# A four-layer graph kernel: search tile 0 takes its norm rows last, index work moves ahead of a split, the second neighbour panel is written out, and a border is reordered

## The chip, the cores and the metric

The kernel runs on one core of one Trainium2 chip. The time is that of one execution on the device, in microseconds, from the first to the last instruction with what the launch puts around them. Three executions of the kernel before took 1617.01, 1620.44 and 1622.06 us; the median is 1620.44. One further execution was profiled.

## The reference, cut to what matters

There are N = 4096 nodes with D = 128 features and one dense 4096 x 4096 adjacency matrix in float32, which every layer multiplies with. Layer 0 has the neighbour search that the change is about:

```
z = leaky_relu(lap_mul(A, x) @ W1 + b1, 0.1)
d2 = sq[:, None] + sq[None, :] - 2 z @ z.T        # sq = row sums of z * z
S = exp(-sqrt(max(d2, 0) + 1e-10) / 2), kept for the 4 nearest of each row, 0 elsewhere
out = lap_mul(S + A, x) @ W2 + b2                  # lap_mul(A, x) = d * (A @ (d * x)), d = 1 / sqrt(row sums)
x = layernorm(x + out)
```

Layer 1 is two graph convolutions relu(A @ (h W) + b), layer 2 a hyperbolic one, layer 3 a normalised one, each with a layernorm of x plus its output. Six products with A are needed after the row sums.

## The kernel before, in words

**Tiling.** A is laid out as `at[panel][piece]`: 4 panels of 1024 output rows (`PANELS`), each of 16 pieces (`PIECES`) of 1 MB. A piece holds two 128 x 1024 tiles. SP streams pieces into a ring of 8 buffers (`raw`); a buffer is given back through the semaphore `raw_free` once PE has used it. `product` (from L1202) multiplies a piece into the panel's accumulator in PSUM in one of two ways. A **whole** piece is one float32 product (L1218). A **split** piece is three float32r products: ACT copies it rounded into `high` (L499, 4 buffers), DVE subtracts that into `low` (L761), and PE multiplies high by xh and xl (L1227) and low by xh (L1233). The tables `WHOLE` (L84) and `WHOLE_FIRST` say which pieces of a stage's later panels and of its first panel are whole. In the neighbour stage, KNN, these are pieces 0 to 8 in later panels and 0 to 5 (`FIRST_SPLIT`) in the first.

**Stages.** SUMS and SMOOTH come first (row sums, first product of A, z). Then the search: for each of 32 tiles of 128 rows PE computes 8 banks of 512 scores as z times z transposed minus half the norms. Per bank it is one matmul of the norm rows h with ones, which opens the accumulation (L1405, four at a time, each on 32 partitions), and three products of the high and low parts of z (L1409 to L1411). ACT evicts two banks at a time (L704), DVE takes the maxima of 64 chunks of each row and finds the best four (L1108 and following), SP stores the scores, and POOL fetches the best chunks back (L448), in which DVE finds the four neighbours (`find`, L1126). The last tile, 31, is searched whole on DVE (L1135, L1137). After 8 tiles the rows of one panel are known, and a chain called NEAR follows in numbered steps: 0 distances and indices, 1 root and exponential on ACT, 3 sum of the weights, 4 root on ACT, 6 x times the new degree factor (L886; waits for `xr`, loaded by ACT in step 0 once `xr_used` has given it back), 7 ACT's DMAs of that product into `scaled_rows` and into xh, 8 its low part xl (L766, L768). Three of the four NEAR chains run inside the tile loop. The fourth runs at the first two pieces of the first KNN panel.

**KNN.** While A is multiplied, POOL gathers the neighbours' rows: 128 indirect DMAs (L472), 32 for a panel, 8 for each of the 4 neighbours, after all rows are stored. Finishing steps of a panel run within the next one, "step q of the old panel at piece t of the new", as `ends_with` (L365) and `BORDER` (L91) say; between KNN panels it is step t - 3 at piece t. Of a KNN panel, DVE weighs and adds the gathered rows in steps 0 to 3 (L907, L909: the picks), PE adds them to the accumulator in step 4 (L1199), ACT reads it in step 5 (L527), PE multiplies by W2 in step 6 (L1180), DVE adds and takes the variances in step 8 (L921 to L776), ACT the root and DVE the normalisation in step 9 (L788), and in step 10 DVE makes the low part of the new x, ACT sends it to DRAM and into xh (L520, L524). On each engine a panel is a list: for every piece t first the engine's work on it (on PE last), then the steps due at t. So a step that waits holds up everything behind it on that engine.

**Borders.** In the first panel of GCN1 the first four pieces are still in place (`kept`), 4 to 7 are split, 8 to 11 whole, 12 to 15 split. The last needs x of the last KNN panel: PE waits for x_ready and x_moved at every fourth piece of a first panel.

**Loops.** The first panel of each stage is written out; the three later ones are one hardware loop per engine, with semaphore targets as expressions in p (`split_count`).

Of the kernel before, what the change touches and what calls it, by code (L numbers as in the profile page):

```python
# [16 lines left out]
PANELS = 4  # L17
PW = N // PANELS
KT = PW // P
# [50 lines left out]
for p, at_piece in ((3, 1), (2, 7), (1, 14)):  # L70
    for i, steps in enumerate(((1,), (3,), (5,), (6, 7), (8, 9), (10, 11))):
# [10 lines left out]

GROUP = 32
WHOLE = {KNN: tuple(range(9)), GCN1: (), GCN2: (4, 5, 8, 11), HYPER: (4, 5, 8, 11), NORMED: (6, 7, 8)}  # L84
WHOLE_FIRST = {KNN: tuple(range(FIRST_SPLIT)), GCN1: (8, 9, 10, 11), GCN2: (), HYPER: (4, 5, 8, 10),
               NORMED: (4, 5, 9, 10, 11)}

# [1 line left out]


BORDER = {  # L91
    KNN: {"pe": {6: (4,), 7: (6,)}, "act": {0: (0,), 7: (5,), 8: (9, 10)}, "dve": {0: (0, 1, 2), 5: (3,), 8: (8, 9, 10)}},
    GCN2: {"pe": {1: (2,), 5: (6,), 6: (8,)}, "act": {0: (0, 1, 5), 6: (6, 7, 8), 7: (9,), 8: (10, 11), 9: (12, 13)},
           "dve": {0: (4, 5), 6: (6, 7), 7: (9, 10), 8: (11,), 9: (12, 13)}},
    HYPER: {"pe": {1: (2,), 5: (6,)}, "act": {0: (0, 1, 4, 5, 6), 6: (7,), 7: (8,), 8: (9, 10, 11)},
            "dve": {0: (4, 5, 6), 6: (7,), 7: (8,), 8: (9, 10, 11)}},
}


def is_first(p):  # L100

    return isinstance(p, int) and p == 0


def whole(s, p):

    return WHOLE_FIRST[s] if is_first(p) else WHOLE[s]


# [29 lines left out]
def build(nc, at, x, w01, b01, w02, b02, w11, b11, w12, b12, w2, w3, out):  # L139
# [8 lines left out]
    with ctx:  # L148
# [121 lines left out]
        def flag(name):  # L270

            if name not in S:
                S[name] = sem(name)
            return S[name]
# [71 lines left out]
        def split_count(s, p, q):  # L346

            def among(r, i, ts):
                return sum(t not in whole(r, i) and not kept(r, i, t) for t in ts)

            every, upto = range(PIECES), range(q + 1)
            n = len(SPLIT) + sum(among(r, i, every) for r in range(KNN, s) for i in range(PANELS))
            if is_first(p):
                return n + among(s, 0, upto)
            return p * among(s, 1, every) + (n + among(s, 0, every) - among(s, 1, every) + among(s, 1, upto))

        def evictions(s, p):

# [3 lines left out]

            return PANELS - p

        def ends_with(s, done, t, engine):  # L365

            if done == NEAR:
                return range(4 * t, 4 * t + 4) if t < 4 else ()
            if s == done == KNN:
                return (t - 3,) if t >= 3 else ()  # L370
            if s != done and done in BORDER:
                return BORDER[done][engine].get(t, ())
            return (t,)
# [106 lines left out]
        def _(act):  # L480
# [195 lines left out]
            def panel(s, p, done, dp):  # L676
                for q in range(PIECES):
                    if not kept(s, p, q) and q not in whole(s, p):
                        high_part(s, p, q)
                    for step in ends_with(s, done, q, "act"):  # L680
                        finish(done, dp, step)

            for p in range(PANELS):
# [24 lines left out]
                        finish(NEAR, p - 1, step)  # L708

            panel(KNN, 0, NEAR, 3)  # L710
            with act.Fori(1, PANELS) as p:
                panel(KNN, p, KNN, p - 1)
            for s in range(GCN1, NORMED + 1):
                panel(s, 0, s - 1, 3)
# [9 lines left out]
        def _(dve):  # L724
# [75 lines left out]
            def finish(s, p, q):  # L800
# [48 lines left out]
                if s == NEAR:  # L849
# [28 lines left out]
                    if q == 6:  # L878
                        dve.wait_ge(flag("near_roots"), p + 1)
                        dve.reciprocal(part(d2_col, place(s, p), KT), c[:, 0, :]).then_inc(flag("d2_col_up"), 1)  # L880
                        dve.wait_ge(flag("d2_col_up"), p + 1)
                        dve.wait_ge(xr_in, 16 * xr_count(NEAR, p))

                        dve.wait_ge(rows_stored, 16 + 16 * p)
                        dve.wait_ge(x_moved[KNN], 16 + 16 * p)
                        TT(rows(t0[:, :]), rows(xr[:, :]), bc(part(d2_col, place(s, p), KT)), ALU.mult)\  # L886
                            .then_inc(flag("near_dx"), 1)
                    if q == 8:
                        dve.wait_ge(flag("near_dx"), p + 1)
                        rest_of_x(KNN, place(s, p), p, t0)  # L890
                        dve.sem_inc(xr_used, 1)

                if s == KNN:
                    if q == 0:
# [174 lines left out]
            def panel(s, p, done, dp):  # L1069
                for q in range(PIECES):  # L1070
                    if q not in whole(s, p) and not kept(s, p, q):
                        low_part(s, p, q)
                    for step in ends_with(s, done, q, "dve"):
                        finish(done, dp, step)

            add_ends = {LAST_SUMMED[0]: ((0, 5), (0, 0), (0, 2)), LAST_SUMMED[0] + 2: ((0, 3),),
# [63 lines left out]
            for tile in range(TILES):  # L1140
                p, k = tile // KT, tile % KT
                if tile == TILES - 1:
                    find(tile - 2)
                    find_in_row(tile)
                else:
                    pick_chunks(tile)
                    if tile >= 2:
                        find(tile - 2)
                if p > 0:
                    for step in {1: (0,), 4: (3,), 6: (6,), 7: (8,)}.get(k, ()):  # L1150
                        finish(NEAR, p - 1, step)
            find(TILES - 2)
            panel(KNN, 0, NEAR, 3)
            with dve.Fori(1, PANELS) as p:
                panel(KNN, p, KNN, p - 1)
            for s in range(GCN1, NORMED + 1):
                panel(s, 0, s - 1, 3)
# [7 lines left out]
        def _(pe):  # L1165
            mm = pe.matmul

            def chunk(t, i):
                return t[:, i * BANK:(i + 1) * BANK]
# [166 lines left out]

            def panel(s, p, done, dp):
                for q in range(PIECES):
                    for step in ends_with(s, done, q, "pe"):
                        finish(done, dp, step)  # L1340
                    product(s, p, q)

# [47 lines left out]
                finish(SMOOTH, 0, q)  # L1390


            pe.wait_ge(flag("h_up"), PANELS)
            pe.wait_ge(flag("z_low"), PANELS)
            pe.wait_ge(flag("sq_col_up"), PANELS)
            with pe.Fori(0, PANELS) as p:
                for k in range(KT):

                    pe.wait_ge(flag("staged"), 2 * (KT * p + k + 1))
                    for i in range(8):  # L1400
                        if i % 4 == 0:

                            pe.wait_ge(flag("scores_out"), 4 * (KT * p + k) + (i + 3) // CH + 1)
                            for g in range(4):
                                mm(chunk(ps, i + g), ones_r[g * GROUP:(g + 1) * GROUP, :],  # L1405
                                   h_rows[g * GROUP:(g + 1) * GROUP, (i + g) * BANK:(i + g + 1) * BANK],
                                   start=True, stop=False)
                        dst = chunk(ps, i)
                        mm(dst, z_tile_h[k % 2][:, :], chunk(zh, i), start=False, stop=False)  # L1409
                        mm(dst, z_tile_h[k % 2][:, :], chunk(zl, i), start=False, stop=False)  # L1410
                        last = mm(dst, z_tile_l[k % 2][:, :], chunk(zh, i), start=False, stop=True)  # L1411
                        if i % CH == CH - 1:
                            last.then_inc(flag("scores_up"), 1)


            pe.wait_ge(flag("scores_out"), 4 + 4 * N // P)
            panel(KNN, 0, NEAR, 3)
            with pe.Fori(1, PANELS) as p:
                panel(KNN, p, KNN, p - 1)
            for s in range(GCN1, NORMED + 1):  # L1420
                panel(s, 0, s - 1, 3)
# [28 lines left out]
```

## Time and profile before

| what | value |
|---|---|
| profiled execution | 1621.05 us |
| its span, first to last instruction | 1619.2 us |
| PE busy (matmul), share of the span | 1486.0 us, 92% |
| DVE busy | 1211.2 us, 75% |
| ACT busy | 740.0 us, 46% |
| POOL busy | 292.8 us, 18% |
| mean granted clock of PE | 0.978 |
| DMA | 529.53 MB, 327 GB/s |
| search (L1405 to L1411) | from 346 to 567 us of the span |
| first, second, third, fourth KNN panel | from 568, 624, 690, 747 us |
| GCN1's first panel | from 804 us |

Busy time of PE is that of pipelined matmuls whose ends are modelled. The clock is a share of 2.4 GHz; 0.50 is 1.2 GHz. "idle before" in a timeline names the engine's idle time ahead of an instruction and what ended it; a "q" after an engine is its queue of DMA issues.

### The profile page before, as it was taken

How to read it: one execution, taken by the hardware profiler on the slowest of the kernel's cores; microseconds unless marked ns; L12 is line 12 of the kernel's file. 1: busy time of each engine (PE TensorE's matmuls, PEld its weight loads, DVE VectorE, ACT ScalarE, POOL GpSimd, SP SyncE). 2: the span in 40 equal slices, each digit the busy share in tenths (PEclk: the TensorE clock that was granted, in tenths of full speed). 3: DMA queues.
4: the chain of work that ended last, by engine and by line, in shares of the span. 5: the costliest groups of instructions: out<-in, count | busy, mean ns of one | idle time of the engine just before them, and what ended most of it. 6: DMA issues, size and time to landing. Idle time of an engine off the chain costs nothing.

```text
span 1619.2 us, 17747 instructions
## 1 busy us (share of the span) xinstructions
PE 1486.0 (92%) x5928; PEld 1032.2 (64%) x5928; DVE 1211.2 (75%) x1520; ACT 740.0 (46%) x564; POOL 292.8 (18%) x326
## 2 busy tenths in 40 slices
PE   0659999979999989799999999999999999999996
PEld 0324456746666645555668888877777677767775
DVE  6888748738999983646777785787867888787776
ACT  0000035636666641321337675766646667464443
POOL 0000000006666537877400000000000000000000
PEclk9979999979999999899999999999999999999999
DMA  9997777838898889799789997999979899699992
GB/s 384 420 401 292 293 286 258 306 129 324 343 365 341 351 296 399 273 368 388 256 332 354 370 365 273 375 353 361 377 271 365 326 351 349 255 367 353 346 376 89
DMA packets 84561, 529.53 MB, mean 327 GB/s; under 512 B 12512, under 2 KB 17632, under 8 KB 29856
## 3 DMA queue, kind: packets, MB, share of 16 engines
q1 hardware_dynamic: 61488, 480.28, 76.3%
q10 hardware_dynamic: 14960, 36.18, 5.8%
q0 software_dynamic: 8064, 12.47, 2.6%
q8 instruction: 25, 0.41, 0.1%
q14 instruction: 24, 0.20, 0.0%
HBM read 440.80 MB, written 75.50 MB: 319 GB/s over the span
## 4 chain that ended last, share of the span: by engine, by line
PE 64%; DVE 17%; issue 6%; DMA 4%; POOL 3%; ACT 2%; DVEq 0%; ACTq 0%; SPq 0%; POOLq 0%
PE ps L1227 22%; PE ps L1233 11%; PE ps L1218 11%; PE ps L1256 5%; DVE a_sum L749 3%; PE ps L1409 3%; DVE low L761 2%; POOL gathered L472 2%; PE ps L1411 2%; PE ps L1410 2%; DMA raw<-at 2%; PE ps L1180 2%; DVE chunk_max L1108 2%; DVE low L756 2%; DMA t<-score_rows,chunk_row 1%
## 5 line engine op out<-in xcount | busy, mean ns | idle before, releaser
L761 DVE TENSOR_TENSOR low<-raw,high 128x2048 fp32r<-128x2048 f32 x225 | 505.6, 2288 | 155.1 <-ACT high L499 152.5
L499 ACT ACTIVATE high<-raw 128x2048 fp32r<-128x2048 f32 x225 | 422.6, 1909 | 129.8 <-PE ps L1233 61.3
L1227 PE MATMUL ps<-high,xh 128*128 128x512 f32 x964 | 309.9, 403 | 13.6 <-ACT high L499 8.8
L1227 PE MATMUL ps<-high,xl 128*128 128x512 f32 x964 | 298.2, 391 | 0.0
L1218 PE MATMUL ps<-raw,xh 128*128 128x512 f32 x632 | 278.2, 594 | 1.1 <-ACT scores L704 1.1
L1233 PE MATMUL ps<-low,xh 128*128 128x512 f32 x964 | 260.0, 392 | 8.1 <-DVE low L761 8.1
L1227 PEld LDWEIGHTS ps<-high,xh 128*128 128x128 f32 x964 | 179.3, 189 | 63.7 <-issue 17.3
L1233 PEld LDWEIGHTS ps<-low,xh 128*128 128x128 f32 x964 | 180.7, 188 | 49.9 <-DVE low L761 12.6
L1218 PEld LDWEIGHTS ps<-raw,xh 128*128 128x128 f32 x632 | 119.6, 191 | 138.7 <-issue 135.3
L1227 PEld LDWEIGHTS ps<-high,xl 128*128 128x128 f32 x964 | 181.6, 188 | 38.5
L704 ACT ACTIVATE scores<-ps 128x1024 f32<-128x1024 f32 x128 | 128.8, 1026 | 87.3 <-PE ps L1411 64.4
L472 POOL DMA_INDIRECT gathered<-scaled_rows,near_i x128 | 154.5, 1207 | 61.6 <-issue 60.1
L1108 DVE TENSOR_REDUCE chunk_max<-scores 128x64 f32<-128x4096 f32 x31 | 136.8, 4413 | 20.5 <-ACT scores L704 20.1
L448 POOL DMA_INDIRECT t<-score_rows,chunk_row x124 | 120.0, 968 | 71.7 <-issue 35.0
L749 DVE TENSOR_TENSOR a_sum<-a_sum,raw 128x2048 f32<-128x2048 f32 x52 | 119.2, 2292 | 12.6 <-DMA raw<-at 9.8
L1409 PE MATMUL ps<-xh,z_tile_h 128*128 128x512 f32 x256 | 108.6, 424 | 0.0
L1411 PE MATMUL ps<-xh,z_tile_l 128*128 128x512 f32 x256 | 101.6, 397 | 0.0
L1410 PE MATMUL ps<-xl,z_tile_h 128*128 128x512 f32 x256 | 101.5, 396 | 0.0
L1256 PE MATMUL ps<-raw,xh 128*128 128x512 f32 x216 | 98.6, 614 | 0.9 <-PE ps L1280 0.9
L527 ACT ACTIVATE t<-ps 128x1024 f32 (+1 forms) x16 | 16.4, 1027 | 164.0 <-PE ps L1199 130.8
L756 DVE TENSOR_TENSOR low<-raw,high 128x2048 fp32r<-128x2048 f32 x25 | 56.5, 2287 | 37.7 <-ACT high L508 37.7
L1192 PE MATMUL ps<-ones,a_sum 128*128 128x1 f32 x64 | 12.5, 326 | 72.3 <-DVE a_sum L804 72.3
(192 smaller groups left out, 1272.2 us busy)
## 6 DMA issues: line engine op xcount, KB each, us to landing
raw<-at SPq DMA_DIRECT2D x388, 1024.0 KB, 6.6
score_rows<-scores SPq DMA_DIRECT2D x31, 2048.0 KB, 6.7
xh<-t ACTq DMA_DIRECT2D x24, 512.0 KB, 7.7
raw_held<-at SPq DMA_DIRECT2D x8, 1024.0 KB, 13.2
xr<-x_in ACTq DMA_DIRECT2D x12, 512.0 KB, 8.8
x_after<-t ACTq DMA_DIRECT2D x12, 512.0 KB, 6.8
xr<-x_after ACTq DMA_DIRECT2D x12, 512.0 KB, 7.9
scaled_rows<-t ACTq DMA_DIRECT2D x4, 512.0 KB, 6.9
```

Of the source, the lines that this page charges most:

```text
L472: pool.indirect_dma_start(out=gathered[:, k, n, :], out_offset=None, in_=scaled_rows[:, :], in_offset=bass.IndirectOffsetOnAxis(ap=near_i[ ...
L499: act.activation(high[:, q % HI], raw[:, slot_of(s, q)], ACT.Copy).then_inc(hi_ready, 1)
L749: ins = TT(a_sum[:, p % 2], a_sum[:, p % 2], buffer(n), ALU.add)
L761: TT(low[:, slot], raw[:, slot], high[:, q % HI].bitcast(F32), ALU.subtract).then_inc(lo_ready, 1)
L1108: dve.tensor_reduce(out=chunk_max[:, i, :], in_=scores[i][:, :].rearrange("p (c d) -> p c d", d=CHUNK), op=ALU.max, axis=AX.X).then_inc(fl ...
L1218: last = mm(acc(p, i * BANK, BANK), xf[b][:, at_tile + j, :], chunk(raw[:, slot, j], i), start=(q, j) == (0, 0), stop=False)
L1227: mm(acc(p, i * BANK, BANK), x_part[:, at_tile + j, :], chunk(high[:, q % HI, j], i), start=(q, j) == (0, 0) and x_part is xh[b], stop=False)
L1233: last = mm(acc(p, i * BANK, BANK), xh[b][:, at_tile + j, :], chunk(low[:, slot, j], i), start=False, stop=(q, j) == (PIECES - 1, JT - 1) ...
L1256: last = mm(acc(p, i * BANK, BANK, SMOOTH), x_tile, chunk(buffer(n)[:, j], i), start=(q, j) == (0, 0), stop=(q, j) == (PIECES - 1, JT - 1))
L1409: mm(dst, z_tile_h[k % 2][:, :], chunk(zh, i), start=False, stop=False)
L1410: mm(dst, z_tile_h[k % 2][:, :], chunk(zl, i), start=False, stop=False)
L1411: last = mm(dst, z_tile_l[k % 2][:, :], chunk(zh, i), start=False, stop=True)
```

## The change

Five edits:

- PE's first search tile: the three products of the first four banks open the accumulation, and only then PE waits for `h_up` and `sq_col_up`, adds the four h matmuls and closes; the same for the second four banks. Two banks' worth of evictions are signalled at once (`scores_up` by 2).
- At the end of the search DVE finds tile 30, then does NEAR steps 0 and 3 of the last panel, step 8 of the panel before, and step 6 of the last, all ahead of the KNN panel. Step 8 of the last comes behind low part 6. `xr_used` is signalled in step 6 and no longer in step 8. ACT does step 7, the DMAs, behind high part 6 (`BEHIND_SEARCH`).
- The second KNN panel is written out; the loop has two panels left. Its whole pieces are 0, 1 and 5 to 11 (`WHOLE_SECOND`), nine as before, and the first panel's steps stand in it as `BEHIND_FIRST` says: on DVE 0 to 3 at pieces 1, 3, 4, 5 and 8 to 10 at 15; on PE 4 and 6 at 10 and 12; on ACT 0, 5, and 9 and 10 at 5, 10 and 15.
- At the border from KNN to GCN1 step 4 goes from piece 6 to 4 and step 6 from 7 to 5 on PE, step 5 from 7 to 5 and 9 and 10 from 8 to 7 on ACT; on DVE the four picks are all at piece 0, step 8 at 6, and 9 and 10 at 7.
- `split_count` and `ends_with` follow.

```diff
+WHOLE_SECOND = (0, 1, 5, 6, 7, 8, 9, 10, 11)
...
-    KNN: {"pe": {6: (4,), 7: (6,)}, "act": {0: (0,), 7: (5,), 8: (9, 10)}, "dve": {0: (0, 1, 2), 5: (3,), 8: (8, 9, 10)}},
+    KNN: {"pe": {4: (4,), 5: (6,)}, "act": {0: (0,), 5: (5,), 7: (9, 10)}, "dve": {0: (0, 1, 2, 3), 6: (8,), 7: (9, 10)}},
...
+BEHIND_SEARCH = {"pe": {}, "act": {0: (0, 1, 4), FIRST_SPLIT: (7,)}, "dve": {FIRST_SPLIT: (8,)}}
+BEHIND_FIRST = {"pe": {10: (4,), 12: (6,)}, "act": {5: (0,), 10: (5,), 15: (9, 10)},
+                "dve": {1: (0,), 3: (1,), 4: (2,), 5: (3,), 15: (8, 9, 10)}}
...
 def whole(s, p):
 
+    if s == KNN and isinstance(p, int) and p == 1:
+        return WHOLE_SECOND
     return WHOLE_FIRST[s] if is_first(p) else WHOLE[s]
...
-            return p * among(s, 1, every) + (n + among(s, 0, every) - among(s, 1, every) + among(s, 1, upto))
+            like = p if isinstance(p, int) else PANELS - 1
+            return p * among(s, like, every) + (n + among(s, 0, every) - among(s, like, every) + among(s, like, upto))
...
             if done == NEAR:
-                return range(4 * t, 4 * t + 4) if t < 4 else ()
+                return BEHIND_SEARCH[engine].get(t, ())
+            if s == done == KNN and is_first(dp):
+                return BEHIND_FIRST[engine].get(t, ())
             if s == done == KNN:
                 return (t - 3,) if t >= 3 else ()
...
             panel(KNN, 0, NEAR, 3)
-            with act.Fori(1, PANELS) as p:
+            panel(KNN, 1, KNN, 0)
+            with act.Fori(2, PANELS) as p:
                 panel(KNN, p, KNN, p - 1)
...
                         TT(rows(t0[:, :]), rows(xr[:, :]), bc(part(d2_col, place(s, p), KT)), ALU.mult)\
                             .then_inc(flag("near_dx"), 1)
+                        dve.wait_ge(flag("near_dx"), p + 1)
+                        dve.sem_inc(xr_used, 1)
                     if q == 8:
-                        dve.wait_ge(flag("near_dx"), p + 1)
                         rest_of_x(KNN, place(s, p), p, t0)
-                        dve.sem_inc(xr_used, 1)
...
                 if p > 0:
                     for step in {1: (0,), 4: (3,), 6: (6,), 7: (8,)}.get(k, ()):
-                        finish(NEAR, p - 1, step)
+                        if tile < TILES - 1:
+                            finish(NEAR, p - 1, step)
             find(TILES - 2)
+            finish(NEAR, 3, 0)
+            finish(NEAR, 3, 3)
+            finish(NEAR, 2, 8)
+            finish(NEAR, 3, 6)
             panel(KNN, 0, NEAR, 3)
-            with dve.Fori(1, PANELS) as p:
+            panel(KNN, 1, KNN, 0)
+            with dve.Fori(2, PANELS) as p:
                 panel(KNN, p, KNN, p - 1)
...
-            pe.wait_ge(flag("h_up"), PANELS)
+            def add_h(i, **kw):
+
+                for g in range(4):
+                    last = mm(chunk(ps, i + g), ones_r[g * GROUP:(g + 1) * GROUP, :],
+                              h_rows[g * GROUP:(g + 1) * GROUP, (i + g) * BANK:(i + g + 1) * BANK], **kw)
+                return last
+
+            def add_products(i, k, start=False, stop=False):
+
+                mm(chunk(ps, i), z_tile_h[k % 2][:, :], chunk(zh, i), start=start, stop=False)
+                mm(chunk(ps, i), z_tile_h[k % 2][:, :], chunk(zl, i), start=False, stop=False)
+                return mm(chunk(ps, i), z_tile_l[k % 2][:, :], chunk(zh, i), start=False, stop=stop)
+
+            def score_tile(p, k):
...
             pe.wait_ge(flag("z_low"), PANELS)
-            pe.wait_ge(flag("sq_col_up"), PANELS)
-            with pe.Fori(0, PANELS) as p:
+            pe.wait_ge(flag("staged"), 2)
+            for i in range(8):
+                add_products(i, 0, start=True)
+                if i % 4 == 3:
+                    pe.wait_ge(flag("h_up"), PANELS)
+                    pe.wait_ge(flag("sq_col_up"), PANELS)
+                    add_h(i - 3, start=False, stop=True).then_inc(flag("scores_up"), 2)
+            for k in range(1, KT):
+                score_tile(0, k)
+            with pe.Fori(1, PANELS) as p:
                 for k in range(KT):
...
+                    score_tile(p, k)
```

`score_tile` holds what the loop's body held. The first eight tiles are now written out on PE and the loop has three passes.

## Rows read from the trace of the kernel before

**Rows 1.** Timeline of the search's start: start us, us, engine, line, operation [idle before].

```profile
335.70 0.30 POOL L457 CAST z_tile_l<-xl 128x128 fp32r<-128x128 f32 x1
...
338.24 3.41 PE L1192 MATMUL ps<-ones,t 128*128 128x1 f32 x16
...
346.44 0.80 PE L1405 MATMUL ps<-h_rows,ones_r 32*128 32x512 f32 x4 [4.78 <-DVE h_rows L847]
...
351.48 0.51 PE L1405 MATMUL ps<-h_rows,ones_r 32*128 32x512 f32 x4
...
354.91 0.50 PE L1405 MATMUL ps<-h_rows,ones_r 32*128 32x512 f32 x4
```

**Rows 2.** Windows: stretch, length, busy us by engine, PEclk, DMA share, GB/s.

```profile
333.00:350.00 17.00, 10.55 (x31) 7.38 (x32) 4.49 (x4) 2.71 (x4) 1.01 (x4) 0.50 0.00 1
...
568.50:624.00 55.50, 50.80 (x169) 33.58 (x170) 44.45 (x54) 22.07 (x15) 27.59 (x20) 0.94 0.88 331
624.00:690.00 66.00, 57.28 (x189) 34.80 (x189) 32.39 (x62) 14.07 (x9) 52.28 (x46) 0.92 0.85 320
690.00:747.00 57.00, 54.26 (x190) 32.68 (x189) 35.60 (x78) 14.08 (x9) 44.84 (x38) 1.00 0.98 370
```

**Rows 3.** Timeline of the search's end: DVE four rows, ACT two, PE one.

```profile
577.13 4.42 DVE L1137 FIND_INDEX8 top_at<-top_v,scores 128x8 uint32<-128x4096 f32 x1
...
581.47 0.67 DVE L766 TENSOR_SCALAR x_cut<-t 128x1024 uint32<-128x1024 uint32 x1
...
587.15 0.17 DVE L877 TENSOR_TENSOR c<-c,a_rows 128x8 f32<-128x8 f32 x1
...
589.59 1.23 DVE L886 TENSOR_TENSOR t<-xr,d_col 128x1024 f32<-128x1024 f32 x1 [1.00 <-DMA xr<-x_in]
...
590.85 0.38 ACTq L570 DMA_DIRECT2D scaled_rows<-t  x1
...
592.05 7.31 ACT L499 ACTIVATE high<-raw 128x2048 fp32r<-128x2048 f32 x4 [3.70 <-issue]
...
594.01 1.22 PE L1227 MATMUL ps<-high,xh 128*128 128x512 f32 x2 [4.70 <-ACT high L499]
```

**Rows 4.** Timeline of the gathers (POOL), the first pick (DVE), step 4 (PE).

```profile
598.07 1.23 POOL L472 DMA_INDIRECT gathered<-scaled_rows,near_i  x1 [21.97 <-issue]
...
615.85 2.41 POOL L472 DMA_INDIRECT gathered<-scaled_rows,near_i  x1 [0.30 <-issue]
...
646.38 0.94 POOL L472 DMA_INDIRECT gathered<-scaled_rows,near_i  x1 [0.30 <-issue]
...
790.01 2.21 POOL L472 DMA_INDIRECT gathered<-scaled_rows,near_i  x1 [0.30 <-issue]
...
620.86 1.66 DVE L907 TENSOR_SCALAR t<-gathered,near_s 128x128 f32<-128x128 f32 x8 [3.42 <-DMA gathered<-scaled_rows,near_i]
...
654.70 3.78 PE L1199 MATMUL ps<-ident,t 128*128 128x128 f32 x16 [6.68 <-DVEq L915]
```

**Rows 5.** Chain that ended last, inside panels: start us, us, what.

```profile
690.03 24.03 PE ps L1218 x56
...
747.11 24.03 PE ps L1218 x56
...
855.00 1.81 PE ps L1227 x8
856.82 0.91 PE ps L1233 x4
```

**Rows 6.** Border panel: timeline of DVE and ACT, then two of the chain.

```profile
826.83 1.23 DVE L921 TENSOR_TENSOR xr<-xr,b_bc 128x1024 f32<-128x1024 f32 x1 [6.04 <-PE ps L1180]
...
836.57 1.20 ACTq L524 DMA_DIRECT2D xh<-t  x1
...
843.26 3.30 issue
846.56 2.08 PE ps L1227 x8
```

More of the change, by code:

```diff
@@ L363, in smooth_ended, with ends_with @@
             return PANELS - p
-        def ends_with(s, done, t, engine):
+        def ends_with(s, done, dp, t, engine):
             if done == NEAR:
-                return range(4 * t, 4 * t + 4) if t < 4 else ()
+                return BEHIND_SEARCH[engine].get(t, ())
+            if s == done == KNN and is_first(dp):
+                return BEHIND_FIRST[engine].get(t, ())
             if s == done == KNN:
@@ L679, in panel @@
                         high_part(s, p, q)
-                    for step in ends_with(s, done, q, "act"):
+                    for step in ends_with(s, done, dp, q, "act"):
                         finish(done, dp, step)
@@ L1072, in panel @@
                         low_part(s, p, q)
-                    for step in ends_with(s, done, q, "dve"):
+                    for step in ends_with(s, done, dp, q, "dve"):
                         finish(done, dp, step)
@@ L1338, in panel @@
                 for q in range(PIECES):
-                    for step in ends_with(s, done, q, "pe"):
+                    for step in ends_with(s, done, dp, q, "pe"):
                         finish(done, dp, step)
@@ L1390, in _ @@
                 finish(SMOOTH, 0, q)
-            pe.wait_ge(flag("h_up"), PANELS)
-            pe.wait_ge(flag("z_low"), PANELS)
-            pe.wait_ge(flag("sq_col_up"), PANELS)
-            with pe.Fori(0, PANELS) as p:
-                for k in range(KT):
[L1399 to L1413, printed above, removed]
@@ new lines, in score_tile @@
+            def score_tile(p, k):
+                pe.wait_ge(flag("staged"), 2 * (KT * p + k + 1))
+                for i in range(8):
+                    if i % 4 == 0:
+                        pe.wait_ge(flag("scores_out"), 4 * (KT * p + k) + (i + 3) // CH + 1)
+                        add_h(i, start=True, stop=False)
+                    last = add_products(i, k, stop=True)
+                    if i % CH == CH - 1:
+                        last.then_inc(flag("scores_up"), 1)
+            pe.wait_ge(flag("z_low"), PANELS)
@@ new lines, in _ @@
+            pe.wait_ge(flag("staged"), 2)
+            for i in range(8):
+                add_products(i, 0, start=True)
[6 more added lines that the diff above has]
+            with pe.Fori(1, PANELS) as p:
+                for k in range(KT):
+                    score_tile(p, k)
@@ L1416, in _ @@
             pe.wait_ge(flag("scores_out"), 4 + 4 * N // P)
             panel(KNN, 0, NEAR, 3)
-            with pe.Fori(1, PANELS) as p:
+            panel(KNN, 1, KNN, 0)
+            with pe.Fori(2, PANELS) as p:
                 panel(KNN, p, KNN, p - 1)
```

## The prediction

> **What bounds the kernel now.** I read the page first, then the windows by panel, then the timelines of single engines around the four edited places, and last the chain. The reader is to see that this is a PE-paced kernel with holes. In the loop panels of the neighbour stage a whole piece costs PE 24.03 / 7 = 3.43 us and a split piece 1.81 + 0.91 = 2.72 us [rows 5]. A panel of 9 whole, 7 split, step 4 and step 6 (1.8 each) should thus take 30.9 + 19.0 + 3.6 = 53.5 us. The third panel takes 57 us, the second 66, and the first, which has 6 whole and 10 split (20.6 + 27.2 = 47.8) takes 55.5 [rows 2]. The excess is waits: 4.70 us in the first for the high part of piece 6 [rows 3], 6.7 us in the second for the picks [rows 4], and after either the clock stands near half for a while (0.94 and 0.92 over the panel, 1.00 in the third) [rows 2]. Two smaller holes: 4.78 us ahead of search tile 0 [rows 1], 3.30 us in the border panel [rows 6].
>
> **Search start.** PE ends the norms at 338.24 + 3.41 = 341.65, waits for h_rows until 346.44, and reaches the second half of tile 0 at 351.48, tile 1 at 354.91 [rows 1]. Now 12 of the 24 products stand ahead of that wait. Their operands are there: the staged copies are done at 336.0 [rows 1]. Through the wait the clock is at 0.50, so at 1.2 GHz [rows 2]; a cold pass of 512 columns took (351.48 - 346.44 - 0.8) / 12 = 0.35 us even with the clock rising at the end, a warm one (354.91 - 351.48 - 0.5) / 12 = 0.24. Bounds for the 12: 2.9 us warm, 5.1 if all cold (0.43 each, estimated as twice a warm step of 0.215 within a piece, 3.43 / 16). I take 5.1: they end at 346.8, just after h is there. Then h 0.5 to 0.8, 12 products 2.9 and h again 0.5: tile 1 starts at 350.7 instead of 354.9. **Gain 4.1 us**, bounds 2.5 (the clock stays low through the rest) and 4.6 (all of the idle less its handover). The evictions come in two bunches of two, each behind four banks; they take 1 us apiece, under the 3.4 us of a half tile. Each later half tile costs PE what it did, so the gain shifts the whole search, if PE paces it; that is a rival below.
>
> **End of search.** Before, DVE ends the last row's search at 577.13 + 4.42, does the old panel's low x (steps at 581.47 to 583.4), finds tile 30, does steps 0 and 3, waits for ACT's root and then for xr, and multiplies at 589.59; ACT sends the rows at 590.85 and only then, at 592.05, starts high part 6, for which PE has waited since 594.01 - 4.70 = 589.3 [rows 3]. After: steps 0 and 3 move up by the 2.0 us of the low x, ending at 585.3 (587.32 before [rows 3]); the low x fills DVE's wait for the root, to 587.2; xr was given back after the multiplication, a good 10 us sooner, so its wait goes. The multiplication runs 587.4 to 588.65, 2.2 earlier. ACT, done with its roots at 592.05 - 3.70 = 588.35 before [rows 3] and so near 586.4 now, makes high part 6 at once, 586.4 to 588.3, before PE needs it. The 4.7 us go, and with them the slow clock and the late low 6, which are the rest of the panel's excess: 55.5 - 47.8 - 4.7 = 3.0, of which I leave 0.2 to handovers. What is late next: ACT issues the two DMAs behind high part 6 (1.0 us), high part 7 ends at 591.8 just in time, and DVE has one more low x (2 us) between low 6 and low 7, whose matmuls then wait about 1.7 us. **Gain 4.7 + 2.8 - 1.7 = 5.8 us** (bounds 3 if the clock dips anyway, 7.3 if low 7 is free). The row store, and POOL behind it, move 2.2 us up: first gather 595.8 instead of 598.07. The other queues are not moved: SP's loads keep their order.
>
> **Second panel.** Before, PE ran 0 to 6 whole, waited for the picks, took steps 4 and 6 at t 7 and 9. Now it does 0, 1 whole, 2 to 4 split, 5 to 9 whole ahead of step 4: 10 pieces, 2 x 3.43 + 3 x 2.72 + 5 x 3.43 = 32.2 us of cover instead of 24.0. It starts at 618.0 (623.8 less 5.8; this and what follows are on the clock of the trace before, the 4.1 us of the start not yet taken off). Gathers: 8 took 615.85 - 598.07 = 17.8 us, 2.22 each, while DVE made low parts; from 615.85 to 646.38 it is 23 in 30.5, 1.33 each, most of them 1.25 [rows 4]. So one gather passes per low part, about 1 us lost for each. The eighth now ends at 613.4 and lands 5 us later (620.86 against 615.85 before): pick 0 at 618.4 to 620.1. Low 2 and 3 follow it, 620.1 to 624.7, just in time for PE at 624.9. Gather 16 ends at 613.4 + 10 + 2 = 625.5, pick 1 at 630.4 to 632.6, and low 4 is queued behind it on DVE: ready 634.9, PE wants it at 632.1. **A new wait of 2.9 us**, whose bounds are 1 (gathers less slow) and 9 (see the rival). Piece 9 ends 636.0 + 17.2 = 653.2; gather 32 ends at 646.5, pick 3 ends at 653.5 (PE got it at 654.7 before [rows 4]), so step 4 waits 0.6 instead of 6.7 and runs at the full clock. Then 10, 11, step 6, and 12 to 15: 6.9 + 3.6 + 10.9. End at 675.1 instead of 689.9. Steps 8 to 10 come after low 15, so no low part waits for them in this panel. **Gain 14.8 - 5.8 = 9.0 us** (bounds 3 and 11.5). The same number of whole pieces is read, so PE's work is the same. The third panel needs picks at 675.1 + 24.0 = 699.1; gather 64 ends at about 691.8 (from 646.7, 32 x 1.25 and an estimated 5 us for 4 low parts and a mask), pick 3 at 698.8: no wait, without slack.
>
> **Border.** Before, PE stands 3.30 us ahead of piece 12 until x of the last panel lands, 846.56 - 836.57 = 10 us after its issue [rows 6]. Now step 4 comes two pieces and step 6 two pieces earlier. Step 6 ends at about 821.3 instead of 826.8; but ACT's read of the accumulator now stands ahead of high 6, so DVE gets to step 8 at 822.05 instead of 826.83. It lasts 6.6, and low 7 queues behind it: ready 831.0, PE wants it at 828.5. So 2.6 us are lost there, and 3.30 + 0.25 (slower restart, 2.08 against 1.81) are won: **gain 1.0 us** (bounds -1 and 3.5). x is then issued at 833.5, lands at 843.5, and PE asks at 845.8. All four picks at t 0 are covered by the four kept pieces; the last gather, at 790.01 before [rows 4], stays within a few us of that while the panel starts at 789, so pick 3 ends at 797.5 and step 4 is asked for at 800.
>
> **A rule weighed.** The gather rows show 2.22 us a gather beside low parts and 1.25 otherwise [rows 4]. The Trainium skill (SBUF — State Buffer, Who interferes with whom) says that a VectorE instruction with two SBUF inputs contends with GpSimd's reads, and infers that descriptor generation is spared, needing the write side. By that inference the case is rival (c); the trace disagrees with it.
>
> **Sum.** 4.1 + 5.8 + 9.0 + 1.0 = 19.9 us. The profiled execution took 1621.05 (span 1619.2 and 1.85 around it), 0.6 above the median: 1601.2 for it, **1600.5** against the median.
>
> **Rivals.**
> (a) Gathers late in the second panel. If the pitch stays at 2.22 through low 4, gather 16 ends at 631.3, low 4 is ready at 640.8, PE idles 8.7 instead of 2.9 and the clock dips as it did after 4.70. About 8 us less gain: **1608.5**. For it: low 2 to 4 now fall among the gathers. Against: nine low parts, not all sixteen gathers, run beside them. Chance 0.17.
> (b) The search is not paced by PE to its end but by DVE or POOL, and the early start is swallowed: **1604.6**. Against: half tiles at 3.43 start to start, and PE all but gapless. Chance 0.10.
> (c) The gathers are no longer slowed where the low parts fall now: the 2.9 us at low 4 and the 0.6 us at step 4 go, **1597**. For it: most gathers of the second panel kept 1.25. Against: 2.22 a gather in the first panel [rows 4]. Chance 0.07.
> (d) Slower than before: POOL becomes the bound. 128 gathers took 598.07 to 792.2 before, 1.52 us each [rows 4], and PE now asks for the last pick about 20 us sooner, with 2.3 us to spare. Each 0.1 us on the mean pitch is 13 us. The result is slower than before once the mean passes about 1.7; at 1.8 it is **1630**. For it: the gathers now run beside more low parts per us. Against: their number beside gathers hardly changes. Chance 0.03.
> (e) Most holes only move, the gain is under 5 us: **1618**. Chance 0.03.
> The forecast itself has 0.60; single terms off by their bounds make it 1596 to 1605.
>
> **How the numbers follow.** The range takes the forecast, (b), (c) and most of (a): 1595.5 to 1608.5. About 0.3%, 4.9 us, is what a measurement of this kernel can tell. Faster by more: all but (d), (e) and a little: 0.93; within: 0.04; slower: 0.03.
>
> **What would show it.** Tile 1's first h matmul about 9 us after the norms end (13.3 before). No gap at piece 6 and a clock of 1.00 in the first panel; a gap of some 1.7 us at low 7. In the second panel a wait of PE for low 4 near 3 us, and under 1.5 at step 4; length 57 us instead of 66. In the border a wait at low 7 in place of the one at piece 12. It would be wrong if step 4 still waits over 3 us, if any half-clock stretch stands after the search begins, or if the later stages change by over 1 us.

## The result, and the profile after

The changed kernel took 1607.57 us (median of 3, 1606.02 to 1608.87) against 1620.44. The ratio is 0.9911, 95% interval 0.9884 to 0.9938, so it is faster by 12.9 us of the medians, and not by the 19.9 that was forecast. The profiled execution took 1606.02 us, with a span of 1604.2, which is 15.0 us less than the span of before. A second timing gave 1607.64 and 0.9913 (0.9895 to 0.9932).

Where the 15.0 us of the two spans lie, by PE's own rows:

| stretch | before, us | after, us | won | forecast |
|---|---|---|---|---|
| to the first whole piece of KNN | 568.45 | 564.15 | 4.3 | 4.1 |
| first KNN panel | 55.37 | 50.88 | 4.5 | 5.8 |
| second KNN panel | 66.05 | 61.24 | 4.8 | 9.0 |
| third and fourth panel, and the border to piece 12 | 156.69 | 156.82 | -0.1 | 1.0 |
| piece 12 of the border panel to the end of the span | 772.64 | 771.11 | 1.5 | 0 |

**The search's start.** The timeline of the changed kernel, PE, then one eviction of ACT further on:

```profile
339.03 1.84 PE L1212 MATMUL ps<-ones,t 128*128 128x1 f32 x16
...
343.38 0.39 PE L1424 MATMUL ps<-xh,z_tile_l 128*128 128x512 f32 x1
...
345.35 0.50 PE L1416 MATMUL ps<-h_rows,ones_r 32*128 32x512 f32 x4 [1.58 <-DVE h_rows L861]
...
348.77 0.74 PE L1416 MATMUL ps<-h_rows,ones_r 32*128 32x512 f32 x8
...
471.24 3.77 ACT L717 ACTIVATE scores<-ps 128x1024 f32<-128x1024 f32 x4 [4.65 <-DMA score_rows<-scores]
```

The last of the 12 early products starts at 343.38, where before the h matmuls began at 346.44 [rows 1]. The norm products took 1.84 us instead of 3.41 [rows 1]: the granted clock rose just ahead of them this time, at 338.8 of the span, and stayed up. PE then waits 1.58 us for h, and tile 1's first half h products are in the row of 348.77 (x8, two sets of four). Tile 1 comes 5.8 us earlier than the 354.91 of [rows 1]. Counted from the start of the norm products it comes 6.6 us earlier (10.1 us behind it, 16.7 before), and the clock is 1.7 of that: the kernel with the border alone has this place as before, had the quick norms too, and needs 15.0. Some of the gain is given back: the gap of 4.65 us ahead of the evictions at 471.24 is ACT waiting until a tile's scores are stored, and there PE takes 4.35 us for a half tile that takes 3.43 otherwise; a second such place costs 0.7. Both places are long in all nine traces that have the index work (4.2 to 4.9 and 3.7 to 4.1 us) and in none of the five without it, so they come with that edit and not with the new start. What differs there is the next load of xr: as `xr_used` is signalled in step 6, ACT issues it 5.2 us behind a panel's row store, and 7.9 us behind it in the kernel without the index work. That this load is what makes the scores' store late is not shown.

**The search's end and the first panel.** DVE, ACT, PE and POOL of the changed kernel:

```profile
578.38 0.43 DVE L1140 MAX8 top_v<-t 128x8 f32<-128x256 f32 x1 [1.00 <-DMA t<-score_rows,chunk_row]
...
584.28 1.22 DVE L900 TENSOR_TENSOR t<-xr,d_col 128x1024 f32<-128x1024 f32 x1
...
583.09 1.89 ACT L512 ACTIVATE high<-raw 128x2048 fp32r<-128x2048 f32 x1
...
585.53 0.38 ACTq L583 DMA_DIRECT2D scaled_rows<-t  x1
...
585.03 0.73 PE L1247 MATMUL ps<-high,xh 128*128 128x512 f32 x2
...
588.00 1.20 PE L1253 MATMUL ps<-low,xh 128*128 128x512 f32 x4 [0.85 <-DVE low L775]
...
592.18 1.21 PE L1253 MATMUL ps<-low,xh 128*128 128x512 f32 x4 [1.18 <-DVE low L775]
...
596.64 2.91 POOL L485 DMA_INDIRECT gathered<-scaled_rows,near_i  x1 [24.66 <-issue]
```

The multiplication (L900) is at 584.28, 1.2 us behind the forecast, which is 583.1 on this clock (587.4 less the 4.3 us of the start). High part 6 starts at 583.09, and PE starts piece 6 at 585.03 without a wait, where it had one of 4.70 us [rows 3]. Low 6 and low 7 make it wait 0.85 and 1.18 us. What the reader is to see is the last row. The rows' store was issued at 585.53, and the first gather starts at 596.64, 11.1 us later. Before, it was 598.07 - 590.85 = 7.2 us [rows 3, 4], and the prediction took 7.2.

**The second panel.** POOL's eighth gather, DVE's picks and low part 4, and three rows of PE:

```profile
612.11 0.94 POOL L485 DMA_INDIRECT gathered<-scaled_rows,near_i  x1 [0.30 <-issue]
...
629.78 2.19 DVE L923 SCALAR_TENSOR_TENSOR t<-gathered,near_s,t 128x128 f32<-128x128 f32 x8 [5.66 <-DMA gathered<-scaled_rows,near_i]
...
632.12 2.29 DVE L775 TENSOR_TENSOR low<-raw,high 128x2048 fp32r<-128x2048 f32 x1
...
651.34 2.19 DVE L923 SCALAR_TENSOR_TENSOR t<-gathered,near_s,t 128x128 f32<-128x128 f32 x8 [11.07 <-DMA gathered<-scaled_rows,near_i]
...
634.46 2.07 PE L1253 MATMUL ps<-low,xh 128*128 128x512 f32 x4 [5.14 <-DVE low L775]
...
636.33 18.76 PE L1238 MATMUL ps<-raw,xh 128*128 128x512 f32 x40
...
654.93 1.95 PE L1219 MATMUL ps<-ident,t 128*128 128x128 f32 x16
```

Pick 1 ends at 629.78 + 2.19 = 631.97, low part 4 is ready at 634.4, and PE has stood 5.14 us for it. Its next matmuls take 2.07 us (1.07 at the full clock) and the five whole pieces 18.76 instead of 17.3: the clock was down again. The windows of the first and second panel show it, 1.00 and 0.94 (before 0.94 and 0.92 [rows 2]):

```profile
564.00:615.00 51.00, 48.81 (x168) 31.57 (x169) 42.52 (x46) 23.87 (x17) 19.85 (x14) 1.00 0.93 350
615.00:676.30 61.30, 56.16 (x190) 34.23 (x189) 30.91 (x63) 12.36 (x8) 48.20 (x44) 0.94 0.89 334
```

Step 4, at 654.93, is not waited for: pick 3 ended at 653.5.

**The third panel and the border.** DVE's first pick of the third panel, then PE at step 4 there, and in the border at low part 7, over the four whole pieces and at piece 12:

```profile
691.74 1.66 DVE L921 TENSOR_SCALAR t<-gathered,near_s 128x128 f32<-128x128 f32 x8 [11.98 <-DMA xh<-t]
...
701.23 2.05 PE L1219 MATMUL ps<-ident,t 128*128 128x128 f32 x16 [0.77 <-DVEq L929]
...
818.15 1.20 PE L1253 MATMUL ps<-low,xh 128*128 128x512 f32 x4 [2.09 <-DVE low L775]
819.19 13.90 PE L1238 MATMUL ps<-raw,xh 128*128 128x512 f32 x32
832.52 1.03 PE L1247 MATMUL ps<-high,xh 128*128 128x512 f32 x2
```

Pick 0 waits 11.98 us for the x transfer of the panel before, not for a gather, and PE stands 0.77 us at step 4. The third panel is 1.0 us longer than before (58.1 us against 57.1), the fourth as long (57.1). In the border low part 7 costs 2.09 us, and piece 12 follows the whole pieces, at 819.19 + 13.90 = 833.09, with no wait (3.30 before [rows 6]).

### The profile page after: what moved, and what is told of

It reads as the page before. It is cut to its first block, busy times and chain, and to the rows that moved or that the text cites. A ratio compares the mean times of both kernels' runs of the same rounds, so it can differ in the third digit from the quotient of the medians.

```text
span 1604.2 us, 17649 instructions
## 1 busy us (share of the span) xinstructions
PE 1481.4 (92%) x5928; PEld 1028.8 (64%) x5928; DVE 1211.2 (76%) x1520; ACT 740.1 (46%) x564; POOL 293.3 (18%) x326
## 4 chain that ended last, share of the span: by engine, by line
PE 47%; DVE 8%; issue 4%; ACT 2%; POOL 1%; DMA 1%; DVEq 0%; ACTq 0%
PE ps L1247 22%; PE ps L1253 11%; PE ps L1238 10%; DVE low L775 3%; PE ps L1200 2%; ACT high L512 2%; POOL gathered L485 1%; PE ps L1219 1%; DVE t L802 1%; DMA xh<-t 1%; DVE stats L788 1%; PE ps L1205 0%; DVE t L923 0%; PE ps L1194 0%; PE ps L1343 0%
## 5 line engine op out<-in xcount | busy, mean ns | idle before, releaser
L540 ACT ACTIVATE t<-ps 128x1024 f32 (+1 forms) x16 | 16.4, 1026 | 153.3 <-PE ps L1219 120.1
```

## The experiments

Two theories were put to the test. **Theory A**: the edits' terms add up, as the prediction summed them. **Theory G**: the gathers decide the second panel. They wait for the rows' store, and the store is slow when PE does not pause, because piece loads are then in flight beside it. What is won ahead of the panel is therefore lost in it.

**One edit alone: the start.** Only the new first search tile; the edit against the kernel before:

```diff
-            pe.wait_ge(flag("h_up"), PANELS)
             pe.wait_ge(flag("z_low"), PANELS)
+            pe.wait_ge(flag("staged"), 2)
+            for i in range(8):
+                add_products(i, 0, start=True)
...
```

> Only the edit of search tile 0; all else as before. Theory (the search is paced by PE): the whole pieces of the neighbour stage begin 4 to 5 us earlier than before, counted from the norm products, and nothing later moves, so 4 to 5 us less in all (about 1616). Rival (part of the 5.3 us seen was the clock that happened to rise during the norm products): 2.5 to 3 us less.

Measured: 1616.79 against 1622.19, ratio 0.9967 (0.9951 to 0.9983), so 5.4 us less, with an interval from 2.8 to 7.9. The gain is whole and the rival of 2.5 to 3 us is at the edge. Its first panel still has the pause (6.10 us), and its first gather came 6.7 us after the store was issued.

**One edit alone: the index work.** `BEHIND_SEARCH`, the four moved steps, and `xr_used` signalled in step 6; the panels and the border as before. Against the kernel before:

```diff
             find(TILES - 2)
+            finish(NEAR, 3, 0)
+            finish(NEAR, 3, 3)
+            finish(NEAR, 2, 8)
+            finish(NEAR, 3, 6)
```

> Only the index work and its ACT step moved; the second panel stays in the loop. Theory G (the second panel's step 4 comes about 57 us after the first gather, and the row store takes 11 us instead of 7 once PE has no pause): the first panel gets 4.5 us shorter, the second 3 longer, 1.5 to 2.5 us less in all. Theory A (the terms add up, as the prediction had it): 4.5 to 5.8 us less in all.

Measured: 1620.97, ratio 0.9984 (0.9968 to 0.9999): 1.2 us by the medians, 2.6 by the ratio. ACT's issue, POOL's first gather and three rows of PE:

```profile
590.54 0.41 ACTq L583 DMA_DIRECT2D scaled_rows<-t  x1
...
602.68 1.88 POOL L485 DMA_INDIRECT gathered<-scaled_rows,near_i  x1 [25.60 <-issue]
...
569.73 20.87 PE L1236 MATMUL ps<-raw,xh 128*128 128x512 f32 x48 [1.11 <-ACT scores L717]
...
619.99 24.19 PE L1236 MATMUL ps<-raw,xh 128*128 128x512 f32 x56
...
654.27 3.78 PE L1217 MATMUL ps<-ident,t 128*128 128x128 f32 x16 [10.08 <-DVEq L928]
...
689.43 5.74 PE L1236 MATMUL ps<-raw,xh 128*128 128x512 f32 x13
```

From 569.73 to 619.99 the first panel takes 50.3 us (55.4 before), from 619.99 to 689.43 the second takes 69.4 (66.05). The store is issued at 590.54, earlier than before, and the first gather starts at 602.68, 4.6 us later than before. Step 4 waits 10.08 us instead of 6.68. The trace speaks against theory A: 5.1 us are won in the first panel and 3.4 lost again in the second. The time alone does not settle it, as its interval runs from 0.2 to 5.2 us and theory A began at 4.5. The search is longer too: from the norm products to the first whole piece it takes 230.2 us, and 228.6 in the kernels with the border alone and with the second panel alone, whose norm products also took 1.84 us.

**One edit alone: the second panel.** `WHOLE_SECOND` and `BEHIND_FIRST`. Against the kernel before:

```diff
             panel(KNN, 0, NEAR, 3)
-            with pe.Fori(1, PANELS) as p:
+            panel(KNN, 1, KNN, 0)
+            with pe.Fori(2, PANELS) as p:
                 panel(KNN, p, KNN, p - 1)
```

> Only the second neighbour panel written out with its whole pieces in the middle. Theory G: the first gather is at 598 as before, low part 4 waits at most 1 us and step 4 at most 1.5, so the second panel takes 55 to 57 us instead of 66, 9 to 11 us less in all. Theory A: the 4.8 us that this panel won in the changed kernel.

Measured: 1612.06 against 1622.19, ratio 0.9927 (0.9899 to 0.9956), 10.1 us less, with an interval from 7.1 to 16.4. ACT, POOL and PE:

```profile
594.53 0.38 ACTq L583 DMA_DIRECT2D scaled_rows<-t  x1
...
599.20 1.83 POOL L485 DMA_INDIRECT gathered<-scaled_rows,near_i  x1 [22.64 <-issue]
...
597.95 1.22 PE L1242 MATMUL ps<-high,xh 128*128 128x512 f32 x2 [8.08 <-ACT high L512]
...
642.63 1.19 PE L1248 MATMUL ps<-low,xh 128*128 128x512 f32 x4 [0.63 <-DVE low L775]
...
662.19 2.05 PE L1214 MATMUL ps<-ident,t 128*128 128x128 f32 x16 [1.20 <-DVEq L929]
```

PE pauses 8.08 us in the first panel, and the gather comes 4.7 us after the issue. Low part 4 then costs 0.63 us and step 4 1.20. The panel takes 55.9 us, against 61.24 in the changed kernel and 66.05 before. So this edit wins 10.1 us in its panel alone, and won 4.8 beside the index work. The first panel is 3.3 us longer in this trace (58.7 us), with its longer pause; both together take 114.6 us, 112.1 in the changed kernel and 121.4 before.

**The changed kernel without the index work.** `xr_used` is signalled in step 8 again, too. This edit and those behind it are against the changed kernel:

```diff
-                return BEHIND_SEARCH[engine].get(t, ())
+                return range(4 * t, 4 * t + 4) if t < 4 else ()
...
             find(TILES - 2)
-            finish(NEAR, 3, 0)
-            finish(NEAR, 3, 3)
-            finish(NEAR, 2, 8)
-            finish(NEAR, 3, 6)
```

> The changed kernel with the index work where it was before. Theory G: the second panel is short again (55 to 57 us) while the first is long (55 us); 14 to 17 us less than before in all, so no slower than the changed kernel with its 13 to 15. Theory A: 4.5 us slower than the changed kernel, about 1612.

Measured: 1607.05, ratio 0.9904 (0.9886 to 0.9922). The changed kernel has 0.9911. The index work brings nothing that can be measured beside the other edits. The pause is 7.33 us, the gather comes 4.8 us after the issue, the first panel takes 57.2 us and the second 56.3. What the index work wins in the first panel, 6.3 us by these traces, goes in the second (5.0) and in the two long half tiles of the search (1.6).

**Loads held while the rows are stored.** SP issues the load of piece 13 only when the rows are stored; the loads behind it wait with it.

```diff
+                    if s == KNN and is_first(p) and t == 13:
+                        sp.wait_ge(rows_stored, 16 + 16 * PANELS)
                     wait_apart(sp, raw_free, n)
```

> The changed kernel, but SP loads piece 13 of the first neighbour panel only once all rows are stored. Theory G (the row store is slow because piece loads share the DMA engines with it): the store's landing, and the first gather, come 4 to 8 us after its issue instead of 11.1, the wait for low part 4 falls from 5.1 us to 1 to 3, the clock stays up, and the time is 3 to 6 us below the changed kernel's. Rival (the store waits on something else, such as the x transfer on the same queue): first gather 11 us after the issue as before, time within 1 us of the changed kernel's.

Measured: 1602.80, ratio 0.9886 (0.9859 to 0.9913). ACT's issue, the first gather, and PE at low part 4:

```profile
585.02 0.38 ACTq L585 DMA_DIRECT2D scaled_rows<-t  x1
...
589.91 2.52 POOL L487 DMA_INDIRECT gathered<-scaled_rows,near_i  x1 [18.08 <-issue]
...
630.99 1.21 PE L1255 MATMUL ps<-low,xh 128*128 128x512 f32 x4 [2.18 <-DVE low L777]
```

The gather comes 4.9 us after the issue and the wait is 2.18 us. The DMA view from the store's issue for some 11 us, first of the changed kernel, then of this one (columns: queue, packets, MB, share; then count, KB each, median us to landing):

```profile
q1 hardware_dynamic: 474, 3.49, 75.1%
q10 hardware_dynamic: 1184, 1.05, 26.0%
...
raw<-at SPq DMA_DIRECT2D x4, 1024.0 KB, 7.4
scaled_rows<-t ACTq DMA_DIRECT2D x1, 512.0 KB, 10.4
xh<-t ACTq DMA_DIRECT2D x1, 512.0 KB, 11.1
```

```profile
q1 hardware_dynamic: 381, 2.82, 65.4%
q10 hardware_dynamic: 1184, 1.05, 27.4%
...
raw<-at SPq DMA_DIRECT2D x4, 1024.0 KB, 6.5
scaled_rows<-t ACTq DMA_DIRECT2D x1, 512.0 KB, 4.2
xh<-t ACTq DMA_DIRECT2D x1, 512.0 KB, 5.0
```

The same two transfers of ACT land after 10.4 and 11.1 us in the one and after 4.2 and 5.0 in the other. The bulk queue, q1, moved 3.49 MB in that stretch in the one and 2.82 in the other. What differs in the code is the one wait.

It was timed again, and the changed kernel beside it.

> The changed kernel once more, on the same chip as the two that follow. Theory G and its rivals alike: 13 to 15 us below the kernel before, the first gather 11 to 12 us after the row store's issue.

> hold_loads once more. Theory G: 3 to 5 us below changed_again, intervals apart or nearly so. Rival (the 4.8 us between two calls was the chips' own difference): within 1.5 us of it.

Measured: the changed kernel 1607.64, 0.9913 (0.9895 to 0.9932), gather 11.2 us after the issue, low part 4 waited for 5.90 us; with the loads held 1604.10, 0.9894 (0.9877 to 0.9911), 4.9 us and 2.35 us. The difference is 3.5 us here and 4.8 between the first runs. The two intervals overlap by nearly half of their width, where they were expected apart or nearly so. The size of the gain is thus known to a few us only, while the mechanism shows in each of the traces.

**Low part 4 ahead of pick 1.**

```diff
-                "dve": {1: (0,), 3: (1,), 4: (2,), 5: (3,), 15: (8, 9, 10)}}
+                "dve": {1: (0,), 4: (1,), 5: (2,), 6: (3,), 15: (8, 9, 10)}}
```

> The changed kernel with low part 4 of the second panel ahead of pick 1 on DVE (picks at pieces 1, 4, 5, 6). Theory G (the last pick sets the panel, whatever PE does before it): the 5.1 us wait at low part 4 goes, and 6 to 7 us of waiting appear at step 4, with the slow clock behind it; time from equal to 2 us above the changed kernel's. Rival (the order of low part 4 and pick 1 is the loss): 5 to 7 us below the changed kernel's.

Measured: 1606.97, ratio 0.9908 (0.9880 to 0.9936). PE's row of step 4:

```profile
653.47 3.11 PE L1219 MATMUL ps<-ident,t 128*128 128x128 f32 x16 [4.61 <-DVEq L929]
```

The wait at low part 4 is gone and 4.61 us stand at step 4, where 6 to 7 were expected. Whichever instruction of DVE waits first, PE gets to step 4 with the last pick.

**Steps 4 and 6 two pieces later.** In addition to the edit above.

```diff
-BEHIND_FIRST = {"pe": {10: (4,), 12: (6,)}, "act": {5: (0,), 10: (5,), 15: (9, 10)},
-                "dve": {1: (0,), 3: (1,), 4: (2,), 5: (3,), 15: (8, 9, 10)}}
+BEHIND_FIRST = {"pe": {12: (4,), 14: (6,)}, "act": {5: (0,), 12: (5,), 15: (9, 10)},
+                "dve": {1: (0,), 4: (1,), 5: (2,), 6: (3,), 15: (8, 9, 10)}}
```

> As low4_first, and steps 4 and 6 two pieces later on PE (at 12 and 14), step 5 with them. Theory G: PE has two more whole pieces, 6.9 us, of cover, so that the last pick is in time; the second panel takes 54 to 56 us instead of 61, and the time is 5 to 7 us below the changed kernel's, less up to 1.5 if the third panel then waits longer for its picks. Rival: no better than low4_first.

Measured: 1608.33, ratio 0.9910 (0.9883 to 0.9937). This expectation missed. The second panel did fall to 54.6 us (617.04 to 671.60). But in the third PE stood 6.91 us at step 4. ACT's transfer of x, the pick that waits for it, and PE:

```profile
677.17 0.51 ACTq L537 DMA_DIRECT2D xh<-t  x1
...
691.17 1.66 DVE L921 TENSOR_SCALAR t<-gathered,near_s 128x128 f32<-128x128 f32 x8 [12.44 <-DMA xh<-t]
...
702.70 3.38 PE L1219 MATMUL ps<-ident,t 128*128 128x128 f32 x16 [6.91 <-DVEq L929]
```

The transfer takes 14.0 us, issue to pick, and the four picks 11.2, of which 2.4 are a wait of the last one for its gathers. Counted from the start of the second panel, the transfer is issued 3.0 us earlier than in the changed kernel (60.1 us into it instead of 63.2), but the panel ends 6.7 us earlier, so PE comes to step 4 of the third panel before its picks are done.

**Both: loads held, and the later steps.**

> Both late_step4 and hold_loads. Theory G: the wait in the second panel is gone already, so the earlier gathers bring only the third panel's 0.8 to 3 us at its step 4: 0 to 3 us below late_step4. Rival (holding loads starves PE later): slower than late_step4.

Measured: 1606.45, ratio 0.9902 (0.9876 to 0.9928). The first gather is 4.9 us after the issue, and the third panel's step 4 still waits 4.62 us. That is 1.9 us below the kernel with the later steps alone and 3.6 above the one with the loads alone held; the three intervals overlap, so the times do not put them in an order.

**Loads held, and low part 4 first.**

> hold_loads with low part 4 ahead of pick 1. Pick 1 ends at 628.5 and holds low part 4 for 2.2 us in hold_loads, pick 3 ends at 649.6, and PE would be at step 4 at 646.7 without that wait. Theory G: a wait of 2 to 3 us at step 4 takes the place of the one at low part 4, so the time is within 1 us of hold_again. Rival (the order is the loss): 2 us below it.

Measured: 1604.26, ratio 0.9900 (0.9881 to 0.9920), the same as with the loads held alone. Step 4 waited 2.48 us in place of the 2.35 at low part 4.

**The border alone.** `BORDER[KNN]` as changed, nothing else.

> Only the border between the neighbour stage and GCN1 reordered. The prediction's term: low part 7 waits 2 to 2.6 us, the 3.3 us ahead of piece 12 go, and 1 us is won in all; rival: the two waits cancel or the new one is larger, 0 to 1 us slower. Neither is clear of the measurement by time, so the trace has to tell: start of the panel to start of piece 12, 42.5 us before.

Measured: 1619.87 against 1620.48, ratio 0.9995 (0.9981 to 1.0008); the time cannot tell. The chain does. It goes through DVE's low part 7 (L774), for which PE waits, and the whole pieces end in piece 12 without one:

```profile
812.92 1.80 PE ps L1212 x16
...
826.34 2.20 DVE low L774
828.59 1.19 PE ps L1246 x4
829.78 13.73 PE ps L1231 x32
843.51 1.85 PE ps L1240 x8
```

Step 4 comes after four pieces of 2.72 us, so the panel began at 802.0, and piece 12 starts at 843.51: 41.5 us, against 42.4 before (from 804.17 in the same chain to 846.56 [rows 6]). 0.9 us are won.

## Why the prediction was right or wrong

The time lay within the range, near its upper end, and the direction was right. The size of the forecast was not: 12.9 us of 19.9.

**Search start, 4.1 us forecast.** Right in size: 4.3 in the trace, 5.4 alone. That the stretch of this one trace meets the forecast is in part luck. I took all 12 products at the low clock; in this execution the clock had risen just ahead of the norms, which gave 1.7 us, and 1.6 were lost again where ACT waits for the store of scores. The kernel without the index work had slow norms (3.41 us) as before, and there the sum is borne out: no wait for h, and tile 1 at about 350.5, where I had 350.7. The claim that every later half tile costs what it did failed in two places, with the index work and not with the new start. Rival (b), that the start is swallowed, did not come true.

**End of search, 5.8.** It gave 4.5. The order of the work came out as forecast (find, roots, low x in the root's shadow, high 6 ahead of the DMAs, no half clock), but about 1 us late: with the low x gone from its front, DVE waited 1.0 us for tile 30's candidates (the row of 578.38), which the sum had at nothing. So low 6, which I had in time, made PE wait 0.85 us. With the 1.18 at low 7 that is 2.0 us and not 1.7, and the panel is 50.88 long where my sum gives 49.7.

**"The row store, and POOL behind it, move 2.2 us up: first gather 595.8."** This is the step that failed. I carried the 7.2 us from issue to first gather over from a trace in which PE stood still at that moment. They are not a constant. Beside the pause of PE in the first panel:

| kernel | pause of PE, us | issue to first gather, us |
|---|---|---|
| before | 4.7 | 7.2 |
| start only | 6.1 | 6.7 |
| index work only | 0 | 12.1 |
| second panel only | 8.1 | 4.7 |
| without the index work | 7.3 | 4.8 |
| changed | 0 | 11.1 |
| changed, loads held | 0 | 4.9 |

The pause itself is not fixed either: where the index work was not moved it was 4.7 to 8.1 us. The last row shows that it is not the pause as such but the piece loads which PE's progress releases. SP's own rows show them; the times are those of issue:

| kernel | SP's last load ahead of the store | rows' store | SP's next loads | first gather |
|---|---|---|---|---|
| before | 589.41 | 590.85 | 599.55 | 598.07 |
| without the index work | 584.94 | 588.26 | 596.93 | 593.10 |
| index work only | 587.26 | 590.54 | 590.69, 594.28, 598.47 | 602.68 |
| changed | 585.11 | 585.53 | 589.28, 593.49, 596.41 | 596.64 |
| changed, loads held | 581.43 | 585.02 | two from 589.27 on | 589.91 |

With a pause SP issues no load for 10 to 12 us around the store, as no buffer comes free. Without one it issues a load every 3 to 4 us. On the changed kernel's clock the first gather was forecast at 591.5 (595.8 less 4.3) and came at 596.64: 1.2 us as the store was issued late, 3.9 between issue and gather. Against the kernel before, the store was issued 5.3 us earlier and the first gather came 1.4 us earlier.

**Second panel, 9.0.** It gave 4.8. The place was right, low part 4 behind pick 1 on DVE, and the size was not, 5.14 us and a fall of the clock instead of 2.9 us. It is rival (a)'s place and near its time (1608.5), but with another cause: (a) let the pitch of the gathers stay at 2.22. The pitch fell to 1.25 as forecast once the low parts of the first panel were done (596.64 to 612.11, seven starts on, then 1.25). My 0.6 us at step 4 was 0. Alone, with an early gather, the panel took 55.9 us, near the 57.1 that I had summed for it.

**Third panel, no wait.** It waited 0.77 us and is 1.0 us longer than before, and for another thing than I watched. I had followed gather 64; the picks waited 11.98 us for the x transfer.

**Border, 1.0.** Right: 0.9 in the traces, with the wait at low 7 of 2.09 us (2.6 forecast) in place of the 3.30.

**The rule weighed.** The Trainium skill (SBUF — State Buffer, Who interferes with whom) infers that a two-input VectorE instruction spares descriptor generation. In the changed kernel gathers again start 2.2 us apart beside low parts and 1.25 us apart without, so the measurement decides against it, and rival (c) did not come true.

**Later stages.** The prediction called itself wrong if they changed by over 1 us. It also did so if any stretch of half clock stood after the search, and one stood behind low part 4. The later stages are 1.5 us shorter in the one pair of traces, with the same code; the kernel with the border alone has a span 1.9 us shorter and a median 0.6 lower, at a term of 0.9. I have not found what it is, and two single executions may differ by this.

## What to carry to other kernels

The time from a DMA's issue to its landing belongs to the moment at which it is issued. When an edit removes a pause, the loads that this pause had let run dry are in flight, and a small transfer on the critical path that followed the pause gets slower; with the index work alone that returned 3.4 of the 5.1 us won. Before moving work ahead of a transfer, ask what else will be in the DMA engines then, and hold back what has time. A chain that ends in a fixed place (store, 32 gathers, picks) should be costed as one from its first transfer to the step that needs it, since reordering what stands around it moves the wait and not the end.

## What the runs showed of the hardware

The rows' store and the x transfer beside it landed 10.4 and 11.1 us after issue, at 512 KB each, with a 1 MB piece load issued every 3 to 4 us, and 4.2 and 5.0 us after it with these loads held. The clock fell after a wait of 5.14 us (0.94 over that panel). The 16 transposes of step 4 took 1.95 to 2.05 us after waits of up to 1.20, 3.11 after 4.61, 3.38 after 6.91 and 3.78 after 10.08, but 3.63 after one of only 2.48 (loads held, low part 4 first), so the length of the wait ahead of a group of matmuls did not by itself say how slowly they ran. Gathers that start 1.25 us apart otherwise start 2.20 us apart while VectorE makes low parts back to back, each a 128 x 2048 subtraction of two SBUF tensors.
